# A graph layer with ordered edges: ten spare buffers of gathered rows instead of six, and a denser schedule of the first gathers

**Trace summary.** How to read it: one execution, slowest core, us unless ns; L and a number is a source line. 1 busy time by engine, 2 the same in 40 slices (tenths; PEclk the granted TensorE clock), 3 DMA queues, 4 the chain that set the end, 5 groups by cost and what they waited for, 6 DMA issues and landing times.

```text
span 714.3 us, 14789 instructions
## 1 busy us (share of the span) xinstructions
PE 553.7 (78%) x3726; PEld 522.2 (73%) x3726; DVE 558.0 (78%) x2369; ACT 508.4 (71%) x1281; POOL 522.9 (73%) x404
## 2 busy tenths in 40 slices
PE   0158888879888987988889688798887988988950
PEld 0148778768888977977779677787786887978950
DVE  8678778878888788889797897788888878876640
ACT  2065778877886887878777788679687787787620
POOL 5633278888888888678888888867888888867583
PEclk9999798997968878889888997979899779779875
DMA  8558579899798798898988979878979799765441
GB/s 208 112 132 227 126 164 207 170 209 188 166 212 171 162 209 168 171 214 156 222 177 176 204 164 201 177 158 196 206 169 212 162 178 213 146 135 99 82 39 11
DMA packets 259846, 119.65 MB, mean 168 GB/s; under 512 B 236597, under 2 KB 250293, under 8 KB 259765
## 3 DMA queue, kind: packets, MB, share of 16 engines
q1 hardware_dynamic: 211380, 84.44, 47.0%
q0 software_dynamic: 34576, 18.40, 21.5%
q10 hardware_dynamic: 13808, 15.87, 9.4%
HBM read 71.75 MB, written 48.07 MB: 168 GB/s over the span
## 4 chain that ended last, share of the span: by engine, by line
PE 41%; ACT 27%; issue 13%; DVE 7%; ACTq 3%; POOL 3%; another core or an unknown queue 3%; DMA 1%; POOLq 0%; DVEq 0%
PE pick_ps L987 18%; ACT node_out L498 14%; PE sums_ps L999 4%; PE sums_ps L1000 4%; PE z_ps L1040 4%; PE z_ps L1041 4%; PE z_ps L1042 3%; POOL out L432 3%; PE trans_ps L1026 3%; ACT log1p L567 2%; ACT log1p L562 2%; ACT log1p L557 2%; ACTq L339 2%; ACT src_h L529 2%
## 5 line engine op out<-in xcount | busy, mean ns | idle before, releaser
L432 POOL DMA_INDIRECT out<-final,scatter_idx x196 | 328.1, 1674 | 79.4 <-issue 57.4
L987 PE MATMUL pick_ps<-onehot,node_out 128*96 x1568 | 183.8, 280 | 123.6 <-issue 63.8
L987 PEld LDWEIGHTS pick_ps<-onehot,node_out 128*96 128x96 f32 x1568 | 170.0, 192 | 149.4 <-issue 149.1
L498 ACT ACTIVATE node_out<-node_x,shift,rstd 128x96 f32<-128x96 f32 x637 | 261.6, 459 | 1.1 <-issue 1.1
L418 POOL DMA_INDIRECT dst_t<-in_x,src_idx x104 | 102.5, 986 | 68.9 <-DVE stats L842 34.1
L726 DVE BATCH_NORM_STATS2 stats<-node_x 128x6 f32<-128x96 f32 x784 | 143.4, 245 | 3.9 <-issue 3.6
L517 ACT ACTIVATE dst_t<-pick_ps 96x336 f32 x98 | 43.4, 443 | 137.1 <-PE pick_ps L987 65.1
L797 DVE TENSOR_TENSOR node_out<-node_out,node_x 128x384 f32<-128x384 f32 x196 | 106.8, 546 | 20.8 <-PE pick_ps L987 18.1
L1040 PE MATMUL z_ps<-w_src,src_t 97*128 97x192 f32 x392 | 110.4, 366 | 4.0 <-issue 3.8
L418 POOL DMA_INDIRECT edge_x<-in_x,src_idx x92 | 89.9, 977 | 28.1 <-issue 27.4
L1041 PE MATMUL z_ps<-w_dst,dst_t 96*128 96x192 f32 x392 | 105.0, 351 | 0.0
(11 more groups left out here) (98 smaller groups left out, 669.2 us busy)
## 6 DMA issues: line engine op xcount, KB each, us to landing
node_x<-in_x SPq DMA_DIRECT2D x48, 768.0 KB
out<-node_out SPq DMA_DIRECT2D x48, 768.0 KB
dst_across<-in_dst_rows ACTq DMA_DIRECT2D x49, 256.0 KB
attr_t<-in_attr_pairs SPq DMA_DIRECT2D x49, 128.0 KB
out<-final,scatter_idx POOLq DMA_INDIRECT x196
low_across<-low_pad ACTq DMA_DIRECT2D x44, 64.0 KB
dst_t<-in_x,src_idx POOLq DMA_INDIRECT x104
edge_x<-in_x,src_idx POOLq DMA_INDIRECT x92
```

The source lines that it names most:

```text
L432: nc.gpsimd.indirect_dma_start(out=out, in_=final[j % FINALS][:, t, :], in_offset=None, out_offset=bass.IndirectOffsetOnAxis(ap=scatter_id ...
L498: last = nc.scalar.activation(node_out[n % NS][:, r, :], node_x[n % NS][:, r, :], ACT.Relu, bias=shift[us][:, c:c + 1], scale=rstd[us][:, ...
L987: last = nc.tensor.matmul(pick_ps[h][0:D, bass.ds(to[b], WINDOW)], node_out[d % NS][:, h * BLOCKS + b, :], onehot[:, bass.ds(of[b], WINDOW ...
```

**Starting point.**

| what | value |
|---|---|
| median of three runs | 714.09 us (708.47 to 714.11) |
| the profiled execution, its own time | 716.05 us |
| its span | 714.3 us |
| granted clock of TensorE, mean | 0.86 |
| busy: PE / DVE / POOL / ACT | 78% / 78% / 73% / 71% |
| DMA, mean over the span | 168 GB/s |

**Computes.**

```python
h = jnp.maximum(_layernorm(x, axis=-1), 0.0)
concat = jnp.concatenate([h[src], h[dst], edge_attr], axis=-1)
gates = jax.nn.sigmoid(concat @ W_e + b_e)
messages = jax.nn.softplus(concat @ W_n + b_n)
gated = gates * messages
h_new = jax.ops.segment_sum(gated, dst, num_segments=n)
edge_count = jax.ops.segment_sum(jnp.ones((dst.shape[0],), h.dtype), dst, num_segments=n)
edge_count = jnp.clip(edge_count, 1.0, None)[:, None]
return x + h + h_new / edge_count
```

**Change tried.** The spare buffers go from six to ten, so they begin 1,536 columns further to the front of `dst_t`, and each is given up one step earlier for its column than before. `EARLY`, the number of steps gathered ahead of the first scatter, is the sum of both kinds of buffers and goes from 10 to 14. The waits of the gathers after the fourth on DVE's statistics let two steps of gathers go for each step of DVE instead of one. The other 35 steps of gathers (39 before) are spread over the same 42 steps by `gathers_before`.

```diff
-SPARES = 6
+SPARES = 10
 EARLY = NS + SPARES
-SPARE_COL = 23040
+SPARE_COL = 21504
...
         def spare_until(v):
 
             first_half = (SPARE_COL + v * TB * D - BEYOND - REACH) * 2 // GROUP + 1
-            return first_half // 2 - 2
+            return first_half // 2 - 3
...
             for i in range(EARLY):
                 if i >= NS:
-                    pool.wait_ge(stats_done, i - NS + 2)
+                    pool.wait_ge(stats_done, (i - NS) // 2 + 2)
                 gather(i)
```

**Effect.** Run time went up by 0.93%.

The change makes the kernel slower. Its median is 716.58 us in 42 runs (711.85 to 722.69), against 712.05 us for the kernel before in 42 runs beside them (702.66 to 716.07). The ratio is 1.0093, with a 95% interval from 1.0074 to 1.0112, which is 6.6 us. The ratio is formed from the fast runs alone, while the two medians, over all 42 runs, lie 4.5 us apart. The profiled execution of the changed kernel is one of the quickest: its span is 710.7 us at a mean granted clock of 0.898, and the profiled one of before has 714.3 us at 0.860.

What follows compares the result with a forecast made beforehand. The prediction took the loop of PE, ACT and DVE, not the gathers, as the bound. About 1 us from fewer gathers in the loop, with little taken back, gave 714.1 - 1 = 713 us, range 706 to 718 us.

Steps and rivals of the forecast that it cites:

- denser gathers before 96 us, where they are 63% busy, take little back: Start, before 96 us: gathers moved there, with DMA engines 63% busy, were to cost little of the 1 us gain.
- Nobody waits for it: POOL, about 80% busy between 96 and 500 us: DVE waited only 0.5 us before the final rows' 49 writes.
- The gain: Steady loop: fewer gathers beside node loads and stores, with DMA engines 83 to 89% busy, may give about 1 us.
- The rival that was named: Loop: POOL's backlog slows it; up to half of 20 us of moved gathers returns, about 704 us; over 1% faster: 0.17.
- The scatters start earlier: First scatter, held by 5 us of gathers until 96.08 us: scatters start about 4 us earlier, but off the path.
- The end: Last scatters: released by DVE after a 6.43 us pause, then back to back for 38 us; only DVE's pace moves them.

**Why the prediction was wrong.**

The prediction said 713 us and about 1 us of gain, within 1% with a chance of 0.72. The median is inside its range and the move is under 1%, but it goes the other way: 6.6 us slower by the ratio of 1.0093, 4.5 us by the medians. That the move is small is luck: it is the sum of a loss and a gain, both larger than anything that the prediction had in its sum.

**Main cause.** Two steps of gathers for each step of DVE make POOL issue sixteen gathers in one run, from 31.6 to 51.5 us. While it does, PE gets its products done only in trickles (of products with constant operands, added there on PE, seventeen records started 0.23 us apart and then only twelve in 10 us), and a group whose last product has its recorded end at 39.2 us is seen by ACT and DVE at 54.3 us; the count of that group is in the trace at 54.16 us, and at 39.21 us in the kernel before. With these waits changed alone, and the buffers left at six, the kernel took 729.5 us against 713.1 us, 16.4 us more, with the same 15 us hole. With the ten buffers and the 14 steps kept and the gathers placed after PE's counts, it took 707.5 us, where the changed kernel took 716.5 us beside it. One run fits less well: with a single pause put into the run of gathers the hole at 39 us went, shorter holds came later, and the first final rows came 8.2 us earlier, but the kernel still took 719.3 us, a ratio of 1.0080. What it lost behind them is open.

**The step that failed: "denser gathers before 96 us, where they are 63% busy, take little back".** The price was looked for in the DMA engines, which had room, and still had it: in the hole they are busy to 19% and move 37 GB/s. It lies in what POOL's run of gathers does to PE; the run was taken as free since POOL was idle there. By the kernel with these waits alone it cost 16.4 us.

**"Nobody waits for it" was read too narrowly.** It is true of the waits for gathers and scatters: DVE still waits 0.5 us in all before the final rows. But POOL slows others without being waited for. The list of waits before the change had the sign: ACT waiting at its copy of the pick products with the releaser "remote", 62.9 us in 23 times, on a kernel of one core. How much of it comes from POOL isn't shown, but it was left out of the sum.

**The gain was right in direction and mis-sized.** Taking four steps of gathers out of the loop was put at 1 us, through the DMA engines. The ratios, 1.0234 with the new waits alone and 1.0093 with the buffers too, make it about 10 us, and the waits of the same kind after 100 us fall from 119 us to between 70 and 106 us in the profiles with ten buffers. The size is uncertain, for these two kernels were not timed side by side: from the first final rows to the end the changed kernel took 15 us less than the kernel before, while on the chip where the new waits alone were timed the two nearest kernels with ten buffers (one pause; products added on PE) took only 4 to 5 us less. The rival that was named, that up to half of the 20 us would come back since POOL does slow the loop, points the right way for the loop. That sentence had the path as the DMA queues or a memory port; what the rows show is that PE's products complete late, and they don't say through what. What the prediction lacked was that POOL's issuing, made denser in the start, costs there.

**The scatters start earlier: did not hold.** They were to start about 4 us earlier, at 92 us. They start at 112.3 us, for DVE's first final rows come 19.6 us later.

**The end held.** The last scatters are still released by DVE after a pause (5.08 us at 663.5 us) and then run back to back for 38 us.

What stays open: by which path POOL's issuing holds PE's products. The Trainium skill, in "Perfetto Trace Analysis", section "DMA Instruction — SWDGE (GPSIMD)", says that the recorded end of such an instruction is the writing of its last descriptor, and not the end of the movement. The trace agrees: POOL's last recorded end in the run is 51.45 us, and the DMA engines still move 49 GB/s from 52 to 53 us and nothing from 53 to 54 us. The hold in the changed kernel outlasts both, for it ends at 54.2 us. With the pause put in, the hold ends at 56.4 us, 0.4 us behind POOL's last recorded end, while the DMA engines still move 49 GB/s from 56 to 57 us. With the gathers placed behind PE's counts, the one hold that is left ends while POOL is still issuing. So neither the end of POOL's run nor the end of the movement marks the end of every hold, and no run separates the writing of descriptors from the movement of the rows. A kernel with other POOL work of the same length in place of the gathers wasn't tried.

**What to carry to other kernels.**

An idle engine is not a free one. Work moved into its idle time is priced by what else runs then, and a queue of indirect DMAs on POOL is best kept short where PE's results are awaited: placing the gathers behind PE's counts, with nothing else altered, was worth 9.0 us of 716.5 us here. In a profile of one core, a wait released by "remote" can be a result that arrives later than its record says, as ACT's wait of 13.66 us was here, and deserves a look at what another engine did just then. A change in two parts should be predicted in two parts: here they were +16.4 us and about -10 us, the second with a doubt of several us, and the small sum hid both.

**What the runs showed of the hardware.**

- A group of products with its recorded end at 39.2 to 39.8 us was seen by ACT at 54.27, 54.91, 54.79 and 54.55 us in the four profiles in which POOL issued sixteen indirect gathers in a row, and at 39.32, 39.37, 39.76 and 39.93 us in the four in which it paused.
- With constant operands and no waits PE started seventeen records 0.23 us apart and then about one to three for each 1.26 us gather of POOL.
- DVE and ACT showed no such effect: while POOL issued gathers, one of DVE's statistics took 0.25 us and ACT's copy 0.45 us, as elsewhere.
- In the loop, where POOL works nearly without a stop, single holds were up to 4.8 us, and not 15 us; only the two behind the long run at 89.5 to 113 us, with the gathers placed behind PE's counts, were near 10 us. Why they are shorter elsewhere isn't shown.
- The hold of the changed kernel ended at 54.2 us, 2.8 us behind POOL's last recorded end and after a stretch from 53 to 54 us in which the DMA engines moved nothing; with one pause in the run the hold ended at 56.4 us, with rows still moving at 49 GB/s.
